# First attention: the reciprocal sums are spread over a head's rows by small transfers, and GpSimd multiplies

## The edit

For pairs 0 to 6 of stage A the products with `pick` are gone. The sync engine copies each block of 32 reciprocal rows twice into a buffer `over_all`, eight transfers a pair, and GpSimd multiplies `ZT` by it, between its additions for the pair two later. The sums of pair p-1 are taken at the end of step p instead of its middle, into bank 4 for pairs 0 to 5, and VectorE takes their reciprocal at the start of step p+1, ahead of its first maxima. For pair 6 sums and reciprocal stay in the middle of the last step. Pair 7, and all of stage E, keep the products with `pick` and the multiply on VectorE.

```diff
@@ -82,6 +82,7 @@
 
         minus_max = sb("minus_max", [P, TT, P])
         over_sum = sb("over_sum", [P, T])
+        over_all = [sb(f"over_all{n}", [P, T]) for n in range(2)]
 
 
         pick = sb("pick", [P, 2, P])
@@ -248,8 +249,13 @@
         def value_bank(stage, g):
             return g % (2 if stage == "A" else 3)
 
-        OVER_BANK = {"A": lambda p, g: (7, 3)[g] if p == PAIRS - 1 else 3 if p == PAIRS - 2 else 4,
-                     "E": lambda p, g: (7, 3)[g] if p == PAIRS - 1 else 3}
+        SPREAD_BY_DMA = {"A": PAIRS - 1, "E": 0}
+
+        def over_bank(p, g):
+            return (7, 3)[g] if p == PAIRS - 1 else 3
+
+        def sum_bank(stage, p):
+            return 6 if p == PAIRS - 1 else 4 if stage == "A" and p < PAIRS - 2 else 3
 
         def by_chunk(v):
             return v.rearrange("p (c t) -> p c t", c=2)
@@ -283,6 +289,24 @@
             for dst, src in expert_loads:
                 sp.dma_start(dst, src).then_inc(experts_in, 16)
 
+
+            def spread_over(stage, p):
+
+                s, groups = att[stage], QUERIES[stage] // (2 * P)
+                sp.wait_ge(s["recip"], p + 1)
+                if p >= 2:
+                    sp.wait_ge(s["norm"], p - 1)
+                wide = over_all[p % 2][:, 0:QUERIES[stage]].rearrange("p (g a c) -> p g a c", a=2, c=P)
+                for hh in range(2):
+                    for parity in range(2):
+                        block = 32 * (2 * parity + hh)
+                        src = over_sum[block:block + 32, 0:P * groups].rearrange("p (g c) -> p g c", c=P)
+                        for r in range(2):
+                            at = DH * hh + 32 * r
+                            sp.dma_start(wide[at:at + 32, :, parity, :], src).then_inc(s["spread"], 16)
+
+            for p in range(PAIRS - 1):
+                spread_over("A", p)
 
             sp.wait_ge(att["A"]["proj"], 2)
             for n in eraw_in:
@@ -362,6 +386,14 @@
                             done += 1
                             pool.wait_ge(lift, done)
 
+            def normalise(stage, p):
+
+                s, queries = att[stage], QUERIES[stage]
+                pool.wait_ge(s["spread"], 16 * 8 * (p + 1))
+                pool.wait_ge(s["z"], p + 1)
+                nc.gpsimd.tensor_tensor(ZT[p][:, 0:queries], ZT[p][:, 0:queries], over_all[p % 2][:, 0:queries], ALU.mult
+                                        ).then_inc(s["norm"], 1)
+
             def add_probs_A(p):
                 s = att["A"]
                 for k in range(1, TT - (p == PAIRS - 1)):
@@ -373,6 +405,10 @@
                     elif p >= 2:
                         pool.wait_ge(s["sum"], p - 1)
                     nc.gpsimd.tensor_tensor(acc[p % 2], first, pt[(TT * p + k) % SLOTS], ALU.add).then_inc(s["padd"], 1)
+                    if p >= 2 and k == (1 if p == PAIRS - 1 else 2):
+                        normalise("A", p - 2)
+                if p == PAIRS - 1:
+                    normalise("A", p - 1)
 
             def add_probs_E(p):
 
@@ -562,7 +598,7 @@
                         if stage == "E":
                             pe.wait_ge(s["k_lo"], p)
                         elif p >= 4:
-                            pe.wait_ge(s["norm"], p - 3)
+                            pe.wait_ge(s["recip"], p - 3)
                     out = ps[:, 4, :] if stage == "A" else ps[:, 5, P:P + OT]
                     mm3(out, cols(wq, slice(P * p, P * p + P)), x_own).then_inc(s["qk_mm"], 1)
 
@@ -602,8 +638,8 @@
                     pe.wait_ge(s["negmax"], n_max * (p + 1))
                     if p == 0:
                         pe.wait_ge(ident_in, 16)
-                    if p >= 2:
-                        pe.wait_ge(*((s["recip"], p - 1) if stage == "A" else (s["norm"], p - 1)))
+                    if stage == "E" and p >= 2:
+                        pe.wait_ge(s["recip" if p - 2 < SPREAD_BY_DMA["E"] else "norm"], p - 1)
                     elif p == 1 and stage == "A":
                         pe.wait_ge(B_["v"], 1)
                     for q in range(nq):
@@ -678,14 +714,16 @@
                     else:
                         pe.wait_ge(s["mrow0"], min(p + 2, PAIRS))
                         pe.wait_ge(s["mrow1"], min(p + 2, PAIRS))
-                        if p >= 1:
-                            pe.wait_ge(s["norm"], p)
+                    if p >= 1:
+                        pe.wait_ge(s["recip" if p - 1 < SPREAD_BY_DMA[stage] else "norm"], p)
+                    if stage == "A" and p < last - 1:
+                        pe.wait_ge(s["q_lo"], min(p + 4, PAIRS))
                     sums_at = 0 if stage == "A" else 2 * OT * (p % 2)
                     src = acc[p % 2] if stage == "A" else acc[1]
                     for i in range(2 * nq):
                         (q, hh), (group, block) = divmod(i, 2), divmod(i, 4)
                         at = sums_at + queries * hh + P * q
-                        ins = mm(ps[32 * block:32 * block + 32, 3, tok[group]], ones[:, 0:32], src[:, at:at + P])
+                        ins = mm(ps[32 * block:32 * block + 32, sum_bank(stage, p), tok[group]], ones[:, 0:32], src[:, at:at + P])
                     ins.then_inc(s["sum"], 1)
 
                 def total_last(step):
@@ -710,19 +748,15 @@
                     if step == n_steps - 1:
                         ins.then_inc(s["sum"], 1)
 
-                def over_rows(p, groups=range(nq // 2)):
-
-
-                    pe.wait_ge(s["recip"], p + 1 + groups[0])
-                    if p == 0:
+                def over_rows(p, g=0):
+
+                    pe.wait_ge(s["recip"], p + 1 + g)
+                    if p == SPREAD_BY_DMA[stage]:
                         pe.wait_ge(pool_const, 5)
-                    if p == last:
-                        pe.wait_ge(s["norm"], last)
-                    if stage == "A" and p < last - 1:
-                        pe.wait_ge(s["q_lo"], min(p + 4, PAIRS))
-                    for g in groups:
-                        for j in range(2):
-                            ins = mm(ps[:, OVER_BANK[stage](p, g), tok[2 * g + j]], pick[:, j], over_sum[:, tok[g]])
+                    if p >= 1:
+                        pe.wait_ge(s["norm"], p)
+                    for j in range(2):
+                        ins = mm(ps[:, over_bank(p, g), tok[2 * g + j]], pick[:, j], over_sum[:, tok[g]])
                     ins.then_inc(s["over"], 1)
 
                 def value(g):
@@ -742,7 +776,8 @@
                         pe.wait_ge(s["k_lo"], PAIRS)
                         pe.wait_ge(s["q_lo"], PAIRS)
                         pe.wait_ge(*((rest_in, 16 * len(rest_loads)) if stage == "A" else (woE_in, 16)))
-                    pe.wait_ge(s["norm"], max(c + 1, last - 1 if stage == "A" else 0) + (groups[0] if c == last else 0))
+                        pe.wait_ge(s["recip"], last - 1)
+                    pe.wait_ge(s["norm"], c + 1 + (groups[0] if c == last else 0))
 
                     for q in range(2 * groups[0], 2 * groups[-1] + 2):
                         half = 2 * q // nq
@@ -807,9 +842,8 @@
                         if more and p >= 1:
                             project_k(p + 2)
                             project_q(p + 2)
-                        if p >= 1:
+                        if p == last:
                             total(p - 1)
-                        if p == last:
                             project_chunk(0)
                             project_chunk(1)
                         max_pair(p + 1, 2)
@@ -818,13 +852,13 @@
                         weigh(p, 1)
                         max_pair(p + 1, 3)
                         score_rows(p, 3)
-                        if p >= 1:
-                            over_rows(p - 1)
                         if p == 0:
                             pe.wait_ge(w_lo, 4)
                             pe.wait_ge(w_lo_pool, 2)
                             project_k(2)
                             project_q(2)
+                        if 1 <= p < last:
+                            total(p - 1)
                         if ahead:
                             max_rows(p + 1)
                         if p == last:
@@ -855,7 +889,7 @@
                         if ahead:
                             max_tile(p + 1, 2)
                         score(p, 2)
-                        if p >= 1:
+                        if p - 1 >= SPREAD_BY_DMA["E"]:
                             over_rows(p - 1)
                         if ahead:
                             max_tile(p + 1, 3)
@@ -877,7 +911,7 @@
                 else:
                     stay_warm(3, 7)
                 for g in range(nq // 2):
-                    over_rows(last, [g])
+                    over_rows(last, g)
                     if stage == "A":
                         project_chunk(NC - 2, [g])
                 for g in range(nq // 2):
@@ -1421,18 +1455,20 @@
 
                 def normalise(p, groups=query_groups):
 
-                    dve.wait_ge(s["over"], p + 1 + groups[0])
```

(17 more changed lines are left out.)

## The program it belongs to

```python
q = jnp.einsum('bsd,hdk->bhsk', x, w_q)
k = jnp.einsum('bsd,hdk->bhsk', x, w_k)
v = jnp.einsum('bsd,hdk->bhsk', x, w_v)
scores = jnp.einsum('bhqk,bhmk->bhqm', q, k) * scale
weights = jax.nn.softmax(scores, axis=-1)
z = jnp.einsum('bhqm,bhmk->bhqk', weights, v)
b, h, s, dk = z.shape
z = jnp.transpose(z, (0, 2, 1, 3)).reshape(b, s, h * dk)
z = jnp.einsum('bse,ed->bsd', z, w_o)
return x + z
```

## Baseline

| | |
|---|---|
| median of 3 runs | 382.95 us |
| profiled execution: its time, its span | 380.13 us, 378.1 us |
| spans of the 8 cores | 375.7 to 378.1 us |
| granted TensorE clock, mean of a core | 0.985 to 0.994 |
| busy share PE, DVE, ACT, POOL | 94%, 69%, 51%, 43% |
| PE's share of the chain that ended last | 77% |

### Its profile

How to read it: one execution, slowest core, us unless ns; L and a number is a source line. 1 busy time by engine, 2 the same in 40 slices (tenths; PEclk the granted TensorE clock), 3 DMA queues, 4 the chain that set the end, 5 groups by cost and what they waited for, 6 DMA issues and landing times.

```text
span 378.1 us, 6487 instructions; the slowest of 8 cores (375.7 to 378.1 us)
## 1 busy us (share of the span) xinstructions
PE 354.2 (94%) x2455; PEld 259.0 (68%) x2455; DVE 261.9 (69%) x535; ACT 192.5 (51%) x361; POOL 161.8 (43%) x130
## 2 busy tenths in 40 slices
PE   7999999999999989999869999978899999997994
PEld 2645564656466878779758888955677777765994
DVE  4675676677730779879789889764787777724555
ACT  4655464544442146363249999446455555532321
POOL 1138565975557223235451122070455666633101
PEclk9999999999999999999969999999999999999899
DMA  7987000000000430000262120012011122100000
GB/s 172 267 205 251 3 0 3 0 3 0 2 2 0 125 98 3 2 0 2 43 136 73 29 57 0 3 33 53 9 46 48 46 48 48 46 2 0 3 0 16
DMA packets 14358, 17.71 MB, mean 47 GB/s; under 512 B 6955, under 2 KB 11000, under 8 KB 13816
## 3 DMA queue, kind: packets, MB, share of 16 engines
q1 hardware_dynamic: 14328, 17.30, 17.9%
HBM read 12.64 MB, written 1.18 MB: 37 GB/s over the span
## 4 chain that ended last, share of the span: by engine, by line
PE 77%; DVE 13%; DMA 3%; ACT 3%; issue 2%; POOL 1%; SPq 1%; DVEq 0%; ACTq 0%
PE ps L503 73%; DVE res L1587 2%; PE ps L920 2%; PE ps L610 1%; DVE stats L1327 1%; DMA arena_r<-k_scratch 1%; DMA arena<-wvA_dram 1%; DVE x L1341 1%; DVE mv L1330 1%; PE ps L524 1%; ACT arena_r L1126 1%; DVE minus_max L1407 1%; DVE minus_max L1417 1%; DMA k_scratch<-arena 1%; ACT arena L1156 1%
## 5 line engine op out<-in xcount | busy, mean ns | idle before, releaser
L503 PE MATMUL ps<-arena_r 64*128 64x512 f32 (+4 forms) x608 | 113.6, 377 | 7.4 <-DMA arena_r<-k_scratch 3.3
L503 PEld LDWEIGHTS ps<-arena_r 64*128 64x128 f32 (+2 forms) x608 | 70.0, 185 | 38.8 <-issue 23.5
L1156 ACT ACTIVATE arena<-ps 128x1024 f32<-128x1024 f32 (+1 forms) x56 | 53.9, 963 | 68.0 <-PE ps L503 64.0
L375 POOL TENSOR_TENSOR arena<-arena 128x1024 f32<-128x1024 f32 x23 | 54.8, 2381 | 31.7 <-ACT arena L1156 30.3
L503 PE MATMUL ps<-wD_h,wqB_h 128*128 128x384 f32 x245 | 59.2, 352 | 0.0
L503 PE MATMUL ps<-arena 128*64 128x512 f32 (+2 forms) x288 | 53.6, 488 | 0.0
L1407 DVE TENSOR_REDUCE minus_max<-ps 128x1 f32<-128x512 f32 x64 | 41.1, 684 | 16.0 <-PE ps L503 15.5
L503 PEld LDWEIGHTS ps<-wD_h,wqB_h 128*128 128x128 f32 x245 | 45.7, 198 | 3.4 <-issue 0.2
L1285 ACT ACTIVATE arena<-ps,negm 128x512 f32<-128x512 f32 x64 | 43.1, 715 | 4.6 <-DVE negm L1663 4.6
L1663 DVE TENSOR_REDUCE negm<-ps 128x1 f32<-128x512 f32 x64 | 40.0, 680 | 4.3 <-PE ps L503 4.3
L503 PE MATMUL ps<-keyh,att_w 128*128 128x256 f32 (+2 forms) x128 | 35.8, 345 | 0.7 <-DVE att_w L1510 0.6
(11 more groups left out here) (209 smaller groups left out, 576.5 us busy)
## 6 DMA issues: line engine op xcount, KB each, us to landing
arena_r<-arena_r SPq DMA_DIRECT2D x16, 148.0 KB, 2.3
gate_up<-gate_up_dram SPq DMA_DIRECT2D x1, 2304.0 KB, 12.5
downF<-downF_dram SPq DMA_DIRECT2D x1, 1152.0 KB, 14.8
arena_r<-q_scratch SPq DMA_DIRECT2D x4, 256.0 KB
arena_r<-k_scratch SPq DMA_DIRECT2D x8, 128.0 KB
arena_r<-arena_r SPq DMA_DIRECT2D x16, 64.0 KB, 2.0
arena<-wvA_dram SPq DMA_DIRECT2D x2, 256.0 KB, 5.0
arena<-w1C_dram SPq DMA_DIRECT2D x1, 512.0 KB, 6.3
```

The source lines that it names most:

```text
L375: nc.gpsimd.tensor_tensor(acc[p % 2], first, pt[(TT * p + k) % SLOTS], ALU.add).then_inc(s["padd"], 1)
L503: return pe.matmul(out, lhsT, rhs, start=start, stop=stop, skip_group_check=True)
L1156: nc.scalar.activation(pt[i % SLOTS][0:n, 0:2 * width].rearrange("p (hh t) -> p hh t", hh=2), ps[0:n, 0:2, 0:width], ACT.Exp).then_inc(s[" ...
```

## Forecast, written ahead of the run

The prediction took TensorE to bound the first attention's eight pair steps. It summed 7.0 - 1.1 - 0.6 = 5.3, less some 0.4 for small waits, to a gain of 4.9 us: 378.0 us, between 376.2 and 381.0.

## Timing with the edit

Run time went down by 1.1%.

The changed kernel takes 379.07 us, the median of 19 runs (376.42 to 381.63), against 383.32 us for the kernel before in 19 runs on the same chips: a ratio of 0.9891 with a 95% interval of 0.9866 to 0.9916. That is 4.2 us, and the interval covers 3.2 to 5.1 us. The profiled execution took 377.38 us with a span of 375.6 us; the spans of its cores are 372.4 to 375.6 us, their granted clocks 0.983 to 0.999.

What follows compares the result with a forecast made beforehand.

Steps and rivals of the forecast that it cites:

- The spreading products cost 1.00 us a pair, for seven pairs: First attention's pair steps: removing these products from TensorE saves 1.00 us of issue a pair, 7.0 us for seven.
- VectorE's reciprocal, put ahead of the first maxima, fits an ordinary step: Ordinary steps of the first attention: the 1.75 us reciprocal ahead of the first maxima meets about 0.6 us of slack.
- the strongest way to the other side: Reciprocal ahead of maxima delays six steps by 1.75 us each, 10.5 against 7.0; about 386.5 us; slower given 0.04.
- 1.1 us lost in the one step where the reciprocal stands behind the context normalisation: Behind the 1.88 us context normalisation the slack is gone, where TensorE already waited for the maxima: cost 1.1 us.
- 0.6 us lost in the step of pair 6, which has no projections: Step without projections: sums had filled a wait for maxima and exponentials; moved to the end they cost 0.6 us again.
- The transfers land 2.5 us after the reciprocal, and pair 6 is ready near 119 us, ahead of a use after 122: First attention: transfers land some 2.5 us after the reciprocal; pair 6's multiply is ready near 119, used after 122.
- The allowance of 0.4 us for small waits: Some 0.4 us taken off the forecast gain of 5.3 us for small waits elsewhere, leaving 4.9 us.

## Review

### Why the prediction was right, and where its steps missed

The prediction was 378.0 us, between 376.2 and 381.0, as a gain of 4.9 us. Measured were 379.07 us and 4.2 us. The main cause is the one it named: TensorE, busy without a gap in the pair steps of the first attention, is rid of the products that spread the reciprocals. With four such products put back in each of six pair steps of the changed kernel, their result read by nobody, those steps grew by 1.05 us each and the kernel took 386.6 us against 382.75 us for the kernel before. VectorE was still without its multiply there, so it was not VectorE's relief that shortened the steps. Beneath the total several terms missed and offset each other, so that the forecast came within 1.1 us of the measured time is in part luck.

- **The spreading products cost 1.00 us a pair, for seven pairs.** Nearly right. The first step shrank by 0.99 us (13.22 to 12.23), the next four by 0.91 us (12.86 to 11.95). Of the missing 0.09 us, 0.06 are the transposed maxima, which now follow the sums directly and take 0.66 us instead of 0.60. Late maxima are not the reason: with products put back ahead of the sums the maxima were ready 1.2 us early (95.06 against 96.25) and their transposes still took 0.66 us. What is, was not tested.
- **VectorE's reciprocal, put ahead of the first maxima, fits an ordinary step.** Right, and with it the strongest way to the other side falls, a delay of 1.75 us in each of six steps. In the changed kernel's step from 77.96 us the reciprocal ends at 79.86, the maxima at 80.99, and their bank is next written at 81.79; TensorE is busy for 11.95 of 11.95 us.
- **1.1 us lost in the one step where the reciprocal stands behind the context normalisation.** Missed; it cost nothing. The wait for maxima that the prediction read in this step, 0.98 us before the change, was that of TensorE's weight loads; its matmuls were busy for 11.62 of 11.83 us. And the prediction moved the reciprocal behind the normalisation, but left out that the normalisation itself would come earlier, as VectorE's multiply (0.69 us) and its wait for TensorE ahead of it had gone. It started 0.19 us before the transposed maxima instead of 0.81 us behind them, and took 1.29 instead of 1.88 us, for a reason that was not looked into. The maxima behind it and the reciprocal ended at 93.8, in time for TensorE at 93.87.
- **0.6 us lost in the step of pair 6, which has no projections.** Right: TensorE waits 0.44 us for maxima and 0.18 us for an exponential where the sums used to stand, and the step gains 0.38 us instead of 1.00.
- **The transfers land 2.5 us after the reciprocal, and pair 6 is ready near 119 us, ahead of a use after 122.** This is the step that failed. One transfer does land in 1.9 us, but the sync engine issues eight, one after another, in 0.6 us each: 6.4 to 7.1 us from reciprocal to last landing. And pair 6's reciprocal had to wait 2.8 us for pair 5's transfers, which read the same buffer. Its multiply ended at 119.8 us, while its use had itself moved forward by 4.8 us, a shift that the prediction did not apply to it. TensorE waited up to 0.8 us, and GpSimd, held up, delayed the normalisation behind the attention by 0.45 us. With a buffer of its own for pair 6 both were gone, 0.7 us in the stretches concerned.
- **Nothing said of the second attention.** Missed. A wait that the first attention needs was written into a function that both share, and TensorE waited there 1.13 us for a reciprocal. With the wait kept out of the second attention its step was 10.06 us again instead of 11.24. The order of work there is unchanged, but its waits are not, and the diff has the line.

The allowance of 0.4 us for small waits stood where some 2.5 us went: 0.4 us in the steps, 0.5 from pair 7's maxima to the last chunk (0.2 of it the wait for pair 6's multiply), 0.45 behind that, 1.17 in the second attention. Waits for copies in the second attention, on two cores, added 0.2 us to the mean. The 1.1 us that were not lost paid for not quite half of that.

On the transfers the Trainium skill, DMA: Bandwidth & Descriptors, in the section "Issuing engines are not separate DMA queues", says that the time to initiate a transfer is usually small relative to the transfer itself. The trace agrees for one (0.6 us of issue, 1.9 us to land) and shows the limit of it for eight in a row: 4.8 us of issue outweigh the 1.9 us of the last landing. The same section says that issuing from several engines saves just that initiation time; no run here tried it.

What stays open: with both waits mended the traces hold 1.9 us less in their stretches, but the mean span of the cores is only 0.85 us less, and the median time (378.55 us) is 4.2 us below the kernel before, as the changed kernel's is. In the profiled run of that variant a start 1.4 us longer and a lower granted clock behind the second attention (0.8 us) outweighed the gain, in stretches that the mends do not touch. Only one execution of each kernel was profiled, so whether its other runs lost it in the same places is not shown.

### What to carry to other kernels

Work taken off an engine that is busy throughout a stage came back here at nearly its full issue time, 0.91 to 0.99 us a pair. That time is found by the start of its successor (1.00 us), not by the row's busy time (1.16). What replaces it must be timed as a chain: count the issues of small transfers one by one (eight of 0.6 us and one landing of 1.9), see who else may touch their source meanwhile, and put its use at the new, earlier time. When stages share a function, read every changed wait once for each stage; an order of work that is unchanged says nothing of it.

### What the runs showed that was not expected

In the second attention the sync engine copies a pair's queries with two transfers, 1.10 us for the two issues in nearly every step. In one step, that of pair 5, it took longer on seven of the eight cores of the changed kernel (1.73 to 2.18 us); on the eighth the two issues for the keys did (1.98 instead of 1.13 us). Where the copies of the keys landed late too, TensorE waited for them. Such waits show on two cores of the changed kernel, on three, three, six and three in the four variants (up to 1.9 us, with the products put back), and on none of the kernel before. The profile's transfers of the run with the reciprocal wait in the first attention only (core 0, 309 to 311 us) show one transfer of instructions in the same moment; the last column is the time to landing, 2.3 and 2.0 us in other steps:

```profile
q8 instruction: 1, 0.02, 4.3%
...
arena_r<-arena_r SPq DMA_DIRECT2D x1, 148.0 KB, 3.5
arena_r<-arena_r SPq DMA_DIRECT2D x1, 64.0 KB, 3.0
```

In the kernel before, core 5 shows the same meeting at 304 to 306 us, with 3.2 us to landing for the queries, and no wait of TensorE. An instruction added or removed may thus shift such a meeting from a harmless step to a costly one; that this is the cause was not tested.
